# Cross-attention with layer norm: first two score steps by query halves, smaller first load, two loads on a second queue, reordered VectorE work

## The edit

- Loads: the first load no longer holds the weights of the second query block; the first half of the context is two loads of 128 keys; weights of the second blocks come in one load. ScalarE's queue issues the second and fifth loads (`w_k0` with `ctx_00`, and `ctx_1`), SyncE's the others.
- Start: nine warm-up matmuls in place of six, and two more behind the first projection. The first two steps are each cut in two units of 256 queries, and the first query half is scored before the second half is projected. The first keys are projected in spans of 128, 128 and 256 keys.
- `probs` has 12 buffers in place of 8; the values are projected later; `attend(0)` comes behind the scores of step 12 in TensorE's order, and six of the `attend` calls come after all scores.
- VectorE adds the bias of the second blocks (ScalarE did), and makes `centre`, `x_high`, `x_low` and the centred output weights among the steps; the divisions stand in both arms of the branch on `bounded`.
- Output: each tile gets its last matmul directly after its others, and VectorE goes tile by tile. ScalarE's queue stores tile 2. SyncE and ScalarE read the flag before the stores.

```diff
--- before.py
+++ after.py
@@ -18,8 +18,9 @@
 Q32 = S // LANES
 STEPS = GROUPS * T
 SLOTS = 3
-PROBS = 8
-WARM_UP = 6
+PROBS = 12
+WARM_UP = 9
+KEEP_WARM = 2
 LN_EPS = 1e-5
 SCORE_SCALE = 1.0 / DK ** 0.5
 
@@ -34,17 +35,24 @@
 AX = mybir.AxisListType
 
 
-PIECES = (("w_q0", D), ("w_q1", D), ("columns", 8), ("x_0", S), ("w_k0", D), ("ctx_0", S), ("x_1", S), ("ctx_1", S),
-          ("w_v", C * D), ("w_k1", D), ("w_o", C * D), ("ident", P), ("head_sum", HEADS // BLOCKS))
-LOADS = (("w_q0", "x_0"), ("w_k0", "ctx_0"), ("x_1", "x_1"), ("ctx_1", "ctx_1"), ("w_v", "w_k1"), ("w_o", "head_sum"))
+PIECES = (("w_q0", D), ("columns", 8), ("x_0", S), ("w_k0", D), ("ctx_00", D), ("ctx_01", D), ("x_1", S), ("ctx_1", S),
+          ("w_q1", D), ("w_k1", D), ("w_v", C * D), ("w_o", C * D), ("ident", P), ("head_sum", HEADS // BLOCKS))
+LOADS = (("w_q0", "x_0"), ("w_k0", "ctx_00"), ("ctx_01", "ctx_01"), ("x_1", "x_1"), ("ctx_1", "ctx_1"), ("w_q1", "w_k1"),
+         ("w_v", "w_v"), ("w_o", "head_sum"))
 VECTORS = ("v_bias", "gamma", "beta")
 
 Q0, K0, K1, Q1 = range(4)
 
 LOWER, O_BIAS = 4, 5
 
-FIRST, SECOND, WHOLE = range(3)
+
+Q0_FIRST, Q0_SECOND, Q1_WHOLE = range(3)
+K0_FIRST, K0_SECOND, K0_REST, K1_WHOLE = range(4)
+K0_SPANS = (slice(0, P), slice(P, 2 * P), slice(2 * P, 4 * P))
 STORES = ((0, 2), (2, 3), (3, 4))
+
+UNITS = [(n, half) for half in range(2) for n in range(2)] + [(n, None) for n in range(2, STEPS)]
+LAST_UNIT = [max(u for u, (n, _) in enumerate(UNITS) if n == step) for step in range(STEPS)]
 
 DIVIDED = GROUPS + 1
...
         row_max, minus_max = sb("row_max", [P, T]), sb("minus_max", [P, T])
-        row_probs, row_probsT = sb("row_probs", [P, T, S]), sb("row_probsT", [P, T, S])
+
+        row_probs, row_probsT = probs[:, 0], probs[:, 1]
 
...
-        k0_banks = pv[:, 1, 0:HALF], pv[:, 1, HALF:S]
+        q0_banks = pv[:, 0, 0:HALF], pv[:, 0, HALF:S]
+        k0_banks = [pv[:, 1, span] for span in K0_SPANS]
         q1_bank, k1_bank = pv[:, 0, :], pv[:, 1, :]
 
-        y_eps = [scores[:, 2, 0, 0:D + 1], scores[:, 2, 1, 0:D + 1], scores[:, 0, 0, 0:D + 1], scores[:, 0, 1, 0:D + 1]]
+
+        y_eps = [scores[:, t // 2, t % 2, 0:D + 1] for t in range(T)]
...
-        w_loaded = [loaded[name] for name in ("w_q0", "w_k0", "w_v", "w_q0")]
-        x_loaded, ctx_loaded = [loaded["w_q0"], loaded["x_1"]], [loaded["w_k0"], loaded["ctx_1"]]
+        x_loaded, ctx_loaded = [loaded["w_q0"], loaded["x_1"]], [loaded["w_k0"], loaded["ctx_01"], loaded["ctx_1"]]
+        block1_w_loaded = loaded["w_q1"]
         qk_bias_loaded, v_w_loaded, o_w_loaded = loaded["w_q0"], loaded["w_v"], loaded["w_o"]
         warm_ready, ones_ready, power_ready = sem("warm_ready"), sem("ones_ready"), sem("power_ready")
-
-        q_projected, q_biased, k_projected, k_biased = [
-            [sem(f"{what}_{i}") for i in range(3)] for what in ("q_projected", "q_biased", "k_projected", "k_biased")]
+        q_projected, q_biased = [[sem(f"{what}_{i}") for i in range(3)] for what in ("q_projected", "q_biased")]
+        k_projected, k_biased = [[sem(f"{what}_{i}") for i in range(4)] for what in ("k_projected", "k_biased")]
         k_doubled, k_masked, k_spread = sem("k_doubled"), sem("k_masked"), sem("k_spread")
         q_doubled, q_rounded, q_spread = sem("q_doubled"), sem("q_rounded"), sem("q_spread")
...
@@ -190,21 +202,23 @@
             def load(first, last):
                 sp.dma_start(inputs[:, columns(first, last)], packed[:, columns(first, last)]).then_inc(loaded[first], 16)
 
-            for first, last in LOADS[:5]:
+
+            for first, last in (LOADS[0], LOADS[2], LOADS[3], LOADS[5], LOADS[6]):
                 load(first, last)
             sp.dma_start(vectors[:, 0:1], vectors_in[0:1].partition_broadcast(P)).then_inc(v_bias_loaded, 16)
-            for first, last in LOADS[5:]:
+            for first, last in LOADS[7:]:
                 load(first, last)
             sp.dma_start(vectors[:, 1:], vectors_in[1:].partition_broadcast(P)).then_inc(vectors_loaded, 16)
+            sp.wait_ge(bound_known, 1)
+            flag = sp.value_load(bounded[0:1, 0:1])
...
             def store(run):
-                for n, (t0, t1) in enumerate(STORES):
+
+                for t0, t1 in (STORES[0], STORES[2]):
                     sp.wait_ge(result_ready, run * T + t1)
                     sp.dma_start(out_rows[:, t0:t1], result[:, t0:t1]).then_inc(stored, 16)
...
-            def project(bank, w, source, half, done=None):
+            def project(bank, w, source, done=None):
...
+                    last = nc.tensor.matmul(bank, w[:, c], source[:, c], start=c == 0, stop=c == C - 1)
                 if done is not None:
                     last.then_inc(done, 1)
 
             def project_q0(half):
                 pe.wait_ge(x_loaded[half], 16)
-                project(q0_banks[half], qk_w[Q0], xT, half, q_projected[half])
-
-            def project_k0(half):
-                pe.wait_ge(ctx_loaded[half], 16)
                 if half:
 
-                    pe.wait_ge(k_biased[FIRST], 1)
-                project(k0_banks[half], qk_w[K0], cT, half, k_projected[half])
+                    pe.wait_ge(q_biased[Q0_FIRST], 1)
...
+
+            def project_k0(i):
+                pe.wait_ge(ctx_loaded[i], 16)
...
+                if i:
+
+                    pe.wait_ge(k_biased[i - 1], 1)
+                project(k0_banks[i], qk_w[K0], cT[i], k_projected[i])
 
             def project_q1(half):
-                pe.wait_ge(x_loaded[half], 16)
-                project(q1_bank[:, half * HALF:(half + 1) * HALF], qk_w[Q1], xT, half, q_projected[WHOLE] if half else None)
-
-            def project_k1():
-                pe.wait_ge(w_loaded[K1], 16)
-                pe.wait_ge(k_biased[SECOND], 1)
...
-                    project(k1_bank[:, half * HALF:(half + 1) * HALF], qk_w[K1], cT, half, k_projected[WHOLE] if half else None)
+                if half == 0:
+                    pe.wait_ge(block1_w_loaded, 16)
+                    pe.wait_ge(q_biased[Q0_SECOND], 1)
+                project(q1_bank[:, half * HALF:(half + 1) * HALF], qk_w[Q1], xT[half], q_projected[Q1_WHOLE] if half else None)
+
+            def project_k1(i):
...
             def project_v(t):
...
                 else:
 
                     pe.wait_ge(v_ready, t)
                 for c in range(C):
-                    last = nc.tensor.matmul(bank, cT[t // 2][:, c, t % 2 * P:(t % 2 + 1) * P], v_w[:, c], start=c == 0,
-                                            stop=c == C - 1)
+                    last = nc.tensor.matmul(bank, key_tile(t)[:, c], v_w[:, c], start=c == 0, stop=c == C - 1)
                 last.then_inc(v_projected, 1)
 
-            def score(n):
+            def score(u):
+                n, half = UNITS[u]
                 g, kt = divmod(n, T)
+                q0, q1 = (0, S) if half is None else (half * HALF, (half + 1) * HALF)
+                if n < 3 and half != 1:
+                    pe.wait_ge(k_biased[n], 1)
                 if n == 0:
-                    for half in range(2):
-                        pe.wait_ge(q_biased[half], 1)
-                    pe.wait_ge(k_biased[FIRST], 1)
-                elif n == 2:
-                    pe.wait_ge(k_biased[SECOND], 1)
-                elif kt == 0:
+                    pe.wait_ge(q_biased[half], 1)
+                elif g and kt == 0:
                     pe.wait_ge(q_spread, g)
                     pe.wait_ge(k_spread, g)
-                if n >= 1:
...
+                if u >= 1:
+
+                    pe.wait_ge(probs_ready, 2 * u - 1)
                 terms = 2 if g else 1
                 for i in range(terms):
                     for j in range(GROUP):
...
@@ -281,12 +298,11 @@
                 g, kt = divmod(n, T)
                 q0, q1 = (0, S) if half is None else (half * HALF, (half + 1) * HALF)
 
-                pe.wait_ge(probs_ready, 2 * n + 1 + half if n == STEPS - 1 else 2 * n + 2)
-                if g == 0:
-                    pe.wait_ge(v_ready, max(kt + 1, 2))
+                pe.wait_ge(probs_ready, 2 * LAST_UNIT[n] + (1 + half if n == STEPS - 1 else 2))
+                if n == 0:
+                    pe.wait_ge(v_ready, T)
                 elif n == T:
-                    pe.wait_ge(v_ready, T)
-                elif n == 2 * T:
+
...
                 pe.wait_ge(o_w_loaded, 16)
-                pe.wait_ge(pv_copied, 1)
+                pe.wait_ge(v_ready, T)
                 for b in range(BLOCKS):
-                    last = nc.tensor.matmul(pv[0:1, 0, b * 8:(b + 1) * 8], peak_product[:, b:b + 1], head_sum,
...
             for _ in range(WARM_UP):
                 nc.tensor.matmul(pv[:, 0, :], warm[:, 0:P], warm[:], start=True, stop=True)
             project_q0(0)
+            for _ in range(KEEP_WARM):
+                nc.tensor.matmul(scores[:, 2, 0, :], warm[:, 0:P], warm[:], start=True, stop=True)
+            project_k0(K0_FIRST)
+            score(0)
+            project_k0(K0_SECOND)
```

(229 more changed lines are left out.)

12 lines of the change are left out of this document (5 added, 7 removed).

## The program it belongs to

```python
# x, ctx_1024: (8, 512, 256) f32; 16 heads of width 16
Q = (x @ Wq.T + bq)    # split in 16 heads
K = (ctx @ Wk.T + bk)
V = (ctx @ Wv.T + bv)
scores = einsum('bhqd,bhkd->bhqk', Q, K) / sqrt(16)
context = einsum('bhqk,bhkd->bhqd', softmax(scores), V)   # heads joined again
y = context @ W_o.T + b_o + x
out = (y - mean(y)) / sqrt(var(y) + 1e-5) * gamma + beta
```

## Where the time went without the edit

| what | before |
|---|---|
| median of 3 runs | 69.07 us |
| the profiled execution's own time | 69.05 us |
| its span on the slowest core | 67.5 us |
| spans of the 8 cores | 63.3 to 67.5 us |
| PE busy | 51.3 us (76%) |
| ACT busy | 36.6 us (54%) |
| DVE busy | 34.2 us (51%) |
| DMA queue q1 | 3.09 MB, 18.1% of 16 engines' span |

### One profiled run, no edit

One profiled execution on the slowest core, in us unless ns is written; L12 is line 12 of the kernel. 1 busy time (PEld: TensorE's weight loads), 2 busy tenths in 40 slices (PEclk: granted clock), 3 DMA queues, 4 the chain that ended last, 5 costly groups with the idle time before them and its releaser, 6 DMA issues.

```text
span 67.5 us, 1201 instructions; the slowest of 8 cores (63.3 to 67.5 us)
## 1 busy us (share of the span) xinstructions
PE 51.3 (76%) x382; PEld 25.8 (38%) x382; DVE 34.2 (51%) x86; ACT 36.6 (54%) x46; POOL 3.3 (5%) x10
## 2 busy tenths in 40 slices
PE   0870399999889899888889888888999189994000
PEld 0300377775264372544212222321325067991000
DVE  2000000038788503724969870288889987509900
ACT  2600001026887799999999999999970000027000
POOL 4200000000000000000000000000000000008300
PEclk9999999999999999999999999999999999999965
DMA  0698998810000000000000000000000000000342
GB/s 0 125 214 169 226 237 191 316 41 0 0 0 0 0 0 0 10 0 0 0 5 0 5 0 10 0 0 0 0 0 0 0 0 10 0 10 0 115 144 71
DMA packets 1721, 3.20 MB, mean 47 GB/s; under 512 B 176, under 2 KB 816, under 8 KB 1712
## 3 DMA queue, kind: packets, MB, share of 16 engines
q1 hardware_dynamic: 1712, 3.09, 18.1%
HBM read 2.56 MB, written 0.52 MB: 46 GB/s over the span
## 4 chain that ended last, share of the span: by engine, by line
PE 41%; ACT 18%; DVE 14%; DMA 10%; issue 8%; DVEq 1%; POOL 1%; POOLq 0%; ACTq 0%
PE scores L275 17%; ACT probs L438 17%; DMA inputs<-packed 10%; PE pv L217 9%; PE scores L217 5%; PE pv L294 4%; PE scores L315 3%; DVE x_low L532 2%; PE scores L318 2%; DVE turned L549 2%; DVE x_high L526 2%; POOL rstd L692 1%; DVE o_w_stats L605 1%; DVE contextT L567 1%; DVEq L665 1%
## 5 line engine op out<-in xcount | busy, mean ns | idle before, releaser
L438 ACT ACTIVATE probs<-scores 128x1024 f32<-128x1024 f32 x32 | 31.0, 1021 | 2.4 <-PE scores L275 1.8
L294 PE MATMUL pv<-probs,v_ones 128*32 128x512 f32 (+1 forms) x160 | 16.0, 514 | 1.8 <-DVE turned L549 1.8
L275 PE MATMUL scores<-q_high,k_parts 32*128 32x512 f32 x48 | 6.1, 489 | 2.7 <-ACT probs L438 2.7
L217 PE MATMUL pv<-inputs 128*128 128x256 f32 x24 | 7.8, 473 | 0.0
L294 PEld LDWEIGHTS pv<-probs,v_ones 128*32 128x32 f32 x160 | 4.3, 109 | 8.6 <-issue 7.8
L454 DVE TENSOR_SCALAR k_rows<-pv,inputs 128x256 f32<-128x256 f32 x2 | 1.0, 484 | 12.0 <-PE pv L217 12.0
L407 ACT ACTIVATE squares<-scores 128x257 f32<-128x257 f32 x4 | 1.5, 385 | 10.2 <-PE scores L323 10.2
L417 ACT ACTIVATE q_rows<-scores,inputs 128x256 f32<-128x256 f32 x2 | 0.9, 474 | 11.2 <-PE scores L217 11.2
L275 PEld LDWEIGHTS scores<-q_high,k_parts 32*128 32x128 f32 x48 | 2.6, 181 | 10.9 <-issue 10.9
L217 PEld LDWEIGHTS pv<-inputs 128*128 128x128 f32 x24 | 5.6, 239 | 2.5 <-issue 1.5
L217 PE MATMUL scores<-inputs 128*128 128x256 f32 x8 | 3.3, 555 | 3.2 <-DMA inputs<-packed 3.2
(11 more groups left out here) (57 smaller groups left out, 52.1 us busy)
## 6 DMA issues: line engine op xcount, KB each, us to landing
inputs<-packed SPq DMA_DIRECT2D x2, 384.0 KB, 8.4
inputs<-packed SPq DMA_DIRECT2D x1, 516.0 KB, 6.6
inputs<-packed SPq DMA_DIRECT2D x2, 256.0 KB, 8.1
inputs<-packed SPq DMA_DIRECT2D x1, 324.0 KB, 9.8
vectors<-vectors_in SPq DMA_DIRECT2D x1, 256.0 KB, 9.7
out<-result SPq DMA_DIRECT2D x1, 256.0 KB, 2.5
out<-result SPq DMA_DIRECT2D x2, 128.0 KB, 2.8
vectors<-vectors_in SPq DMA_DIRECT2D x1, 128.0 KB, 9.4
```

The costliest lines, as they stand in the source:

```text
L217: last = nc.tensor.matmul(bank, w[:, c], source[half][:, c], start=c == 0, stop=c == C - 1)
L275: last = nc.tensor.matmul(score_bank(n, j), keys[:, kt * P:(kt + 1) * P], queries, start=i == 0, stop=i == terms - 1)
L294: last = nc.tensor.matmul(context_bank(g, q0, q1)[LANES * j:LANES * (j + 1)], v_ones[:, kt, GROUP * g + j, :], probs[:, n % PROBS, j, q0:q ...
L438: nc.scalar.activation(to, of, ACT.Exp, scale=SCORE_SCALE).then_inc(probs_ready, 1)
```

## On the chip

The kernel now needs 21.9% more time.

The kernel after takes 84.16 us (median of 4 runs, 83.57 to 84.87) against 69.00 us before (median of 4): a ratio of 1.219, 95% interval 1.203 to 1.236. It is 22% slower, where 65.0 us had been forecast.

A forecast was written before the change was run, and what follows sets the result against it. The prediction took a serial start, ScalarE's pace in the steps and a tail to set the end. Its terms, -5.5 + 1.5 - 0.7 + 1.6 - 1.1 = -4.2 us, gave 65.0 us, range 62.7 to 67.3.

The forecast's parts named there:

- First load: In the serial start: the smaller first load was estimated to end 0.7 us earlier.
- First exponential: End of the serial start: fewer projections, a smaller load and half a score step put it at 10.9 us, 5.5 earlier.
- Cutting the first two steps in query halves: Early ScalarE steps: the later query half's projection and the fixed part of eight small exponentials hand back 1.5 us.
- Bias taken from ScalarE: In ScalarE's steps: the bias of 0.69 us leaves ScalarE, counted as 0.7 us gained.
- named rival: VectorE stalls 3 us for the last load, two queues slow the start 1 us: 69.1 us; no separate chance given.
- Tail: After the last scores: seven steps of full products instead of three, net loss 1.6 us; output gives 1.1 us back.
- the wait of 1.83 us: In the tail before: TensorE's wait for VectorE, claimed to go because x and the weights are split earlier.
- the output: End of the tail: tile by tile, squares, root and gain run under later tiles' matmuls, giving 1.1 us back.

## Review

### Why the prediction was wrong

The prediction was 65.0 us (62.7 to 67.3), with a chance of 0.03 for a kernel slower by over 2%. The kernel took 84.16 us against 69.00 us.

**Main cause.** TensorE's clock fell to 1.2 GHz early on five of the eight cores and stayed there for up to 37.5 us in one piece (on core 6 only the pace of its matmuls shows it). When TensorE's waits were filled with dummy matmuls, and nothing was taken away, the clock stayed at 2.4 GHz until 66 us or later on all eight cores and the kernel took 71.94 us: at least 12.2 of the 15.2 us went with the clock. The fillings were 20 warm-up matmuls in place of 9, twelve dummy matmuls in four waits of 0.7 to 0.9 us of the first steps, and eight in one wait of 1.77 us for VectorE's value bias at 30 us. The warm-up alone gave 81.77 us, the twelve alone 76.08 us, both 73.57 us, and the eight on top of both 71.94 us. On three cores of the changed kernel the clock fell at 8.1 to 8.8 us, right behind a wait of 2.2 to 2.7 us for the first load, and the thin steps did not bring it back for long; with that wait filled it still fell on seven cores between 13.0 and 15.2 us. The Trainium skill, page "TensorE: Matmul & The Clock Gate", section "A second HAM failure mode: psum-queue depth-cycling", tells of a kernel in which short idles between groups of matmuls made the clock swing between its two levels. The traces here agree in part: with the longer warm-up, two or three waits of 0.71 to 0.85 us between short groups stood ahead of the fall on seven cores. There the clock then stayed low for 17 to 34 us in one piece, where a swing would have it change again and again.

**The step that failed: full pace of TensorE was taken for given.** Before, twenty projection matmuls stood ahead of the first scores. On core 7 they ran back to back, started at half pace (four in 2.04 us) and ended at the full one (four in 1.03 us), and from there on the waits in a step were 0.2 us. PE of core 7 before:

```profile
7.83 2.04 PE L217 MATMUL scores<-inputs 128*128 128x256 f32 x4 [3.23 <-DMA inputs<-packed]
...
14.18 1.03 PE L217 MATMUL pv<-inputs 128*128 128x256 f32 x4
...
17.55 1.14 PE L275 MATMUL scores<-q_rows,k_rows 16*128 16x512 f32 x8 [0.19 <-ACT probs L438]
```

The prediction counted this block only as a delay of the first exponential, and its removal as gain. With the block in place every core was at the full pace when its scores began. With eight of the twenty moved behind the second step in the kernel before, and the first value projections one step on with them, one core ran at half clock for 13.7 us and the time was 73.55 us, in a single run. The trace before had the evidence: the first four projections took 2.04 us where later ones of the same shape took 1.03.

**Why it cost so much.** ScalarE paced the steps at 2.0 us, and TensorE waited only 0.2 us in each, so it had little to spare. At half clock a step with a projection and scores fills 3.16 us, so TensorE paces, from the third step to the last exponential 38.6 us in place of 30.7. The forecast never asked what a step costs at the other clock level.

**The terms of the sum at the full clock** (a full-clock core before against a full-clock core after):

- First load, forecast 0.7 us earlier: it was not, in one execution of each kernel. The first projection began at 5.1 to 7.8 us before, mean 6.4, and at 5.8 to 8.2 us after, mean 7.1. The smaller load shares the time with a second queue's loads; what part that has in the delay was not tried.
- First exponential: from the first projection on it came 3.4 us sooner between full-clock cores, and 5.1 us sooner than on the core the forecast was made from. The forecast was 4.8 without the load. So the term held against that core, whose first projections ran at half pace, and was 1.4 us too large between cores at the full clock; core 2 after, which ran mostly at the low clock, came 3.4 us sooner than that core.
- Cutting the first two steps in query halves, forecast to hand back 1.5 us: it handed back 3.6 (8.4 against 4.8 us from the first exponential to the third step's). The eight small exponentials are 0.5 us dearer in all; the rest is four waits of 0.98, 1.53, 0.63 and 0.88 us for scores, where there were two of 0.45 us before, as each half unit stands behind a projection and a bias made just in time. With whole steps and the same late projections the time was 82.43 us, so the halves as such did not decide the result.
- Bias taken from ScalarE, forecast gain 0.7 us: its work is gone, but ScalarE then waited 1.58, 0.22 and 0.68 us for scores, since the value bias came late in VectorE's queue. From the third step's exponentials to the last one's end 1.7 us were lost (30.7 against 29.0). The prediction had put no price on VectorE's added work short of its named rival.
- Tail, from the end of the last exponential on: 0.5 us lost was forecast, 0.8 measured. Up to the first matmul of the output 1.6 us lost was forecast and 1.4 measured (7.5 against 6.1 us), with seven steps of full products behind the last scores and the wait of 1.83 us gone; the output gave back 0.6 us (10.7 against 11.3) where 1.1 was forecast. In TensorE's new order `attend(0)` follows the scores of unit 12; with four half units at the start that is step 10, counted from 0, and not step 12.

Together the change costs 2.6 us from the first projection on between cores at the full clock, and 1.0 us against core 7 before, where a gain of 3.5 us was forecast. The kernel whose waits were filled was still 3.9% slower than the one before; its slowest core also began its first projection at 8.4 us, behind the longer warm-up, and what each part has in the 3.9% was not separated. In the prediction's arithmetic two figures are 0.1 us off: 69.07 less 4.2 is 64.9, and 65.0 with 3 and 1 us added is 69.0.

**The rival that was named** was that VectorE stands still for the last load and that two queues slow the first one. The first half did not occur: on core 7 VectorE filled `centre` at 18.75 us directly behind its spreading work. The first projection did start 0.7 us later in the mean. The rival that mattered, the clock, was not named.

### What to carry to other kernels

Ahead of thinning TensorE's work, look at what its matmuls cost at the start and later. If the same shape takes twice as long at the start (2.04 against 1.03 us here), the stretch between may be what brings the pace up, and removing it may not be free. Where a change makes TensorE wait for results made just in time, price the steps at both clock levels, for every core. A spread of 15 us between cores that run the same program, with mean clocks of 0.74 to 1.00, is the sign to look for first; a few dummy matmuls in the waits are a cheap test of it.

### What the runs showed of the hardware

- A busy TensorE did not bring the clock back. Core 2 of the changed kernel, windows of 4 us (busy us and instructions of PE, PEld, DVE, ACT, POOL; granted clock; DMA share; GB/s):

```profile
24.00:28.00 4.00, 4.00 (x16) 1.69 (x12) 3.62 (x11) 1.94 (x2) 0.00 (x0) 0.50 0.00 0
...
44.00:48.00 4.00, 4.00 (x18) 2.04 (x20) 2.43 (x6) 2.08 (x3) 0.00 (x0) 0.50 0.01 2
```

  From 24 to 52 us PE is busy for 27.60 of 28.00 us, at 0.50. Scores that use 16 or 32 rows of the array alternate with 128-row projections here. The Trainium skill, page "TensorE: Matmul & The Clock Gate", section "What's actually happening" of Part 1, says that activity releases the throttle and that the state depends on how busy PE has been. The trace differs if busy is read as the busy time of a profile. Which property of these matmuls keeps the clock low was not tried.
- One wait could be enough at the full clock: after 1.74 to 1.77 us without a matmul, behind steps with waits of 0.2 us, all eight cores of the kernel with the longer warm-up and the twelve dummy matmuls lost it, for 3.4 to 10.2 us. It is not certain, though. In each of the other three executions of that kernel one or two cores have a mean clock of 0.995 or more (a missing record is not excluded there), and core 7 of the changed kernel had the same wait of 1.75 us, and the early ones too, and kept 1.00 to 66.4 of its 66.5 us. Cores that ran the same program at the same pace differed in this, so one core's trace does not settle it.
- The granted clock of a core is a record of changes, and ahead of its first record the row shows 1.00. Core 6 after has a mean clock of 0.966, with its first record at 37.7 us, and a span of 80.8 us, yet its early projections take 2.08 us for four, as on core 2. The duration of a known matmul is the surer reading.
